# Products of 128 output partitions made as four products on 32 columns of the array each

## The edit

`product` makes each product as four, on 32 columns of the weights each, which write 32 output partitions each. The two scatter stages, which called the matmul themselves, now go through it. The transposes, and the matmuls that were on 32 rows or 32 columns, stay as they are.

```diff
+        strips = [slice(j, j + 32) for j in range(0, P, 32)]
+
         def product(dst, pairs):
+
             for n, (a, c) in enumerate(pairs):
-                last = nc.tensor.matmul(dst, a, c, start=(n == 0), stop=(n == len(pairs) - 1))
+                for j in strips:
+                    last = nc.tensor.matmul(dst[j], a[:, j], c, start=(n == 0), stop=(n == len(pairs) - 1))
             return last
...
                 for e in range(2):
                     t = 2 * pr + e
-                    last = nc.tensor.matmul(dst[:, e * D:(e + 1) * D], sel_t[:, t * P:(t + 1) * P], att[:],
-                                            start=True, stop=True)
+                    last = product(dst[:, e * D:(e + 1) * D], [(sel_t[:, t * P:(t + 1) * P], att[:])])
                 last.then_inc(done["scat"], 1)
```

## What the kernel has to compute

```python
# x: (8, 512, 256), ctx: (8, 1024, 256), mask: (8, 512, 1024); 16 heads of 16
q, k, v = heads(layernorm(x) @ w_q.T), heads(ctx @ w_k.T), heads(ctx @ w_v.T)
a = softmax(where(mask, -1e9, q @ k.T / 4))
x = x + merge(a @ v) @ w_o.T

y = layernorm(x)
_, idx = top_k(y @ w_router, 128)
s = y[idx]
q, k, v = heads(rmsnorm(s, g1) @ W_qkv.T)
s1 = s + merge(softmax(causal(q @ k.T / 4)) @ v) @ W_out.T
h = rmsnorm(s1, g2)
out = s1 + (silu(h @ W1.T) * (h @ W2.T)) @ W3.T
x = x + y.at[idx].set(out)
```

## Where the time went without the edit

| | |
|---|---|
| median of 3 runs | 990.09 us (987.76 to 990.77) |
| the profiled execution, its own time | 990.22 us |
| span of the profile | 988.5 us |
| granted TensorE clock, mean | 0.993 of full speed |
| TensorE matmuls busy | 928.7 us, 94%, 6144 records |
| TensorE weight loads busy | 380.7 us, 39%, 6149 records |
| VectorE busy | 340.5 us, 34% |
| ScalarE busy | 575.0 us, 58% |
| GpSimd busy | 78.8 us, 8% |

### Its profile

How to read it: one execution, slowest core, us unless ns; L and a number is a source line. 1 busy time by engine, 2 the same in 40 slices (tenths; PEclk the granted TensorE clock), 3 DMA queues, 4 the chain that set the end, 5 groups by cost and what they waited for, 6 DMA issues and landing times. The chain is left out here.

```text
span 988.5 us, 16927 instructions
## 1 busy us (share of the span) xinstructions
PE 928.7 (94%) x6144; PEld 380.7 (39%) x6149; DVE 340.5 (34%) x886; ACT 575.0 (58%) x653; POOL 78.8 (8%) x130
## 2 busy tenths in 40 slices
PE   7999999999999999999999999999999999899864
PEld 3333233444334433444334433334334342334444
DVE  2122136232543227331453215331263315321631
ACT  2566756565566656665575656666666656675010
POOL 4000100010100101110000101001001100010010
PEclk9999999999999999999999999999999999999997
DMA  4140200020010200020010200002000000000000
GB/s 165 58 161 1 70 1 22 23 70 23 9 36 1 71 22 23 22 68 24 2 43 2 70 23 22 23 1 70 22 1 22 29 22 1 23 2 22 1 1 24
DMA packets 23757, 31.94 MB, mean 32 GB/s; under 512 B 1102, under 2 KB 20856, under 8 KB 23672
## 3 DMA queue, kind: packets, MB, share of 16 engines
q1 hardware_dynamic: 23672, 30.81, 9.4%
HBM read 26.61 MB, written 4.19 MB: 31 GB/s over the span
## 5 line engine op out<-in xcount | busy, mean ns | idle before, releaser
L463 ACT ACTIVATE probs<-pair_bank 128x1024 f32<-128x1024 f32 x512 | 496.2, 1021 | 290.3 <-ACTq L462 290.3
L433 PE MATMUL pair_bank<-q_sb,k_sb 32*128 32x512 f32 x2048 | 293.5, 641 | 12.4 <-PEq L431 12.2
L452 PE MATMUL o_bank<-probs,va 128*32 128x512 f32 x2048 | 273.0, 604 | 3.0 <-PEq L446 1.8
L433 PEld LDWEIGHTS pair_bank<-q_sb,k_sb 32*128 32x128 f32 x2048 | 82.1, 183 | 125.4 <-issue 121.2
L452 PEld LDWEIGHTS o_bank<-probs,va 128*32 128x32 f32 x2048 | 40.7, 108 | 195.0 <-issue 117.1
L248 PE MATMUL m_bank<-wv_sb,ctx_in 128*128 128x256 f32 x256 | 64.5, 395 | 0.0
L541 DVE STREAM_TRANSPOSE o_blk<-o_bank 128x512 f32<-128x512 f32 x32 | 22.9, 717 | 111.8 <-DVEq L540 111.8
L248 PE MATMUL m_bank<-ctx_in,wk_sb 128*128 128x512 f32 x120 | 59.5, 618 | 0.0
L248 PEld LDWEIGHTS m_bank<-wv_sb,ctx_in 128*128 128x128 f32 x256 | 46.3, 191 | 31.2 <-issue 26.2
L582 DVE TENSOR_SCALAR va<-m_bank,valid 128x256 f32<-128x256 f32 x64 | 28.0, 479 | 85.6 <-DVEq L576 85.6
L248 PEld LDWEIGHTS m_bank<-hid_t,w 128*128 128x128 f32 x360 | 43.7, 196 | 24.9 <-issue 24.9
(11 more groups left out here) (168 smaller groups left out, 672.1 us busy)
## 6 DMA issues: line engine op xcount, KB each, us to landing
ctx_in<-in_ctxT SPq DMA_DIRECT2D x8, 1024.0 KB, 7.4
x_in<-in_x SPq DMA_DIRECT2D x8, 512.0 KB, 3.9
x<-in_x SPq DMA_DIRECT2D x8, 512.0 KB, 3.8
mask_in<-in_mask SPq DMA_DIRECT2D x8, 512.0 KB, 3.8
out_dram<-out_sb SPq DMA_DIRECT2D x8, 512.0 KB, 2.8
mask_row<-in_mask SPq DMA_DIRECT2D x8, 128.0 KB, 5.2
wqkv<-in_wqkvT SPq DMA_DIRECT2D x1, 768.0 KB
w<-in_w1T SPq DMA_DIRECT2D x1, 682.0 KB
```

The costliest lines, as they stand in the source:

```text
L433: last = nc.tensor.matmul(pair_bank[pairs[r // 2]][:, r % 2], key_tile(b, s, r), query_tile(b, s, r), start=True, stop=True)
L452: last = nc.tensor.matmul(o_bank[32 * r:32 * r + 32], va[b % 2][:, t, HV * h:HV * h + 32], probs[s % 2][:, r], start=(t == 0), stop=(t == ...
L463: nc.scalar.activation(probs[s % 2][:, 2 * e:2 * e + 2, :], pair_bank[p][:], ACT.Exp, scale=HD ** -0.5).then_inc(s_free[p], 1)
```

## A guess before measuring

TensorE was taken to bound the kernel. 167 stages in the loop at 0.18 us gave 30 us, less 6 us returning as waits: 990 - 24 = 966 us, 8 in 10 between 954 and 986.

## Measured

The kernel now needs 2.7% less time.

The changed kernel takes 962.63 us, the median of 4 runs (961.86 to 963.80), beside 989.69 us of the kernel before (987.76 to 990.77). The ratio is 0.9733, with a 95% interval of 0.9718 to 0.9749: 2.7% faster, 27 us.

What follows compares the result with a forecast made beforehand.

Steps and rivals of the forecast that it cites:

- That TensorE bounds the kernel and stages sit in its chain: Whole kernel: TensorE's matmuls busy 928.7 of 988.5 us; products sit between a step's values and the next step's scores.
- The gain per stage: Values plus product stage, start to start: 1.87 us with pv against 2.05 with wout, so 0.18 us cheaper in strips.
- How the gain is made up: Of 0.18 us a stage, 0.10 lies in the values ahead, which need not drain before their successor.
- What comes back as waits: Part of the loop's 30 us gain returns as waits on other engines; 6 us taken off.
- the two waits that the prediction named: The gather waiting for a selection made on other engines, already 10.0 us, and steps without a stage waiting for ScalarE.
- The total: Whole kernel: 990 - 24 = 966 us.
- That the last batch's tail gains nothing: After the loop, the last batch's tail is a chain of latencies and gains nothing.
- The way to slower, issue or weight loading of four times the instructions: Long runs of strips bound by issue or weight loading, plus a few instruction fetch stalls: about 1005 us; slower given 0.13.

## Review

### Why the prediction was right in direction and size, and where its terms differ

The main cause: the values (the attention's probabilities times V) are made in tiles of 128 rows by 32 columns, and a product on the whole array behind them was a change of tile shape. TensorE let the values' last pass (four records side by side, each on 32 columns) run out and then loaded the new weights in the open. With the products in the same shape their weights are loaded behind the values' last pass. That is worth 0.19 to 0.23 us for each stage, about 0.11 of it before the first load and 0.10 for the load, less some 0.02 at the way out. When only the first product of each stage was put in strips, the values ahead got their 0.11 us, but the change of shape stood inside the stage and the kernel took 993.51 us. When one product on the whole array was added ahead of each stage of the changed kernel, it took 51.6 us more than with the same product added in strips. Why a change of shape costs 0.11 us before the load is not shown.

- **That TensorE bounds the kernel and stages sit in its chain** held: its busy time fell by 31.9 us and the profiled span by 26.5.
- **The gain per stage** was forecast as 0.18 us, read from one stage that was already in strips (pv, the attention of the selected tokens) beside one on the whole array with as many columns (wout). Measured were 0.19 us on wout, 0.20 on most stages and 0.23 on those of 128 columns. It does not go with the columns, so multiplying by the number of stages was the right sum: 167 x 0.18 = 30 us forecast, 32.3 us of busy time saved up to the last batch's last values.
- **How the gain is made up** was told in part only: the prediction said that the values need not drain, or run out, before their successor, and named 0.10 us for it. The other half, on the stage's own side, it read off without a cause. It is the first weight load, which was in the open. With two strips of 64 columns, a third shape, the drain was back (values 0.99 us) but the load was shorter, and the kernel took 979.42 us: over a third of the gain was kept. That run had been expected to lose all of it, and the expectation missed for this reason.
- **What comes back as waits** was put at 6 us; TensorE's idle time up to the last values grew by 7.2 us. Of the two waits that the prediction named, that of the scores for ScalarE's exponentials grew by 1.7 us and that of the gather by 0.2. The largest it did not name: six times the values wait until VectorE has emptied their bank, 5.2 us where it was 1.8. Stages that wait for inputs or their bank make up most of the rest.
- **The total** came nearer than its terms, and that was partly luck: the gain was forecast 2.3 us too small and the waits 1.2 us too small, and these offset each other, 24 us forecast beside 25.1 up to the last values.
- **That the last batch's tail gains nothing** held: from its start to the issue of the last store it took 65.80 us before and 65.85 after. There stages stand beside whole-array transposes, and the gather, from its start to that of the transposes behind it, even lost a little: 1.80 us before (937.63 to 939.43), 1.87 after (912.51 to 914.38). The whole span gained 1.4 us more, behind the issue of the last store, which was 9.75 us from the end before and 8.35 after. With only the first product of each stage in strips it was 8.2, though there as before each stage ends on the whole array; so the shape of the products does not account for it, and its cause is open.
- **The way to slower, issue or weight loading of four times the instructions**, did not come about: strips of one pass start 7 ns apart, and passes of four follow each other at 109 ns at 128 columns, where one on the whole array took 112. An extra product in strips of 128 columns cost 0.22 us where it was added. A longer program was to cost stalls in fetching: 85 packets of instructions were fetched where there were 53, and the one wait inside the loop for which the profile shows no cause was 0.5 us, where it had been 0.7.

The Trainium skill, "TensorEngine Tiling (Array Packing)", section "Tiling Modes", says that a change of tiling mode drains TensorE, and a mere change of tile does not. The traces agree: the first load of another shape starts 0.11 us after the values' last pass has streamed, that of the same shape 0.01 us after the pass has begun.

The Trainium skill, "TensorE: Matmul & The Clock Gate", section "LDWEIGHTS (loading the stationary operand)", gives a load as its columns divided by 1.2 in ns; by that figure the load in the open is an estimated 107 ns on 128 columns and 53 on 64. The traces agree on what a load in the open adds: the first matmul's record is 0.10 us longer than later ones on the whole array, and 0.05 us longer on 64 columns. The load records themselves are longer than that, 196 ns in the mean on 128 columns, 137 on 64 and 111 on 32, and grow by 0.8 to 0.9 ns a column.

### What to carry to other kernels

Where a kernel mixes packed and full products on TensorE, count the changes of tile shape in its order of work, and not the matmuls: each that was spared was worth about 0.2 us here, and products that could do without strips were cheaper in strips because their neighbours were in strips. The price is best read off a place where both cases stand in one trace, from start to start, with the weight loads beside the matmuls. Strips of another width than the neighbours' (64 columns beside 32) kept little over a third of the gain, and a change moved from the entry into the stage kept nothing.

An engine that is busy a third of the time can still hold up the one that was made faster. VectorE did the same work in the same time (340.5 and 340.8 us busy), but the six waits of the values for it grew from 1.8 to 5.2 us; in the one looked at, it came to the values' bank straight from selecting tokens, with 0.19 us idle in between.

### What was not expected of the hardware

Cutting a product in four costs nothing inside a run of such products: four f32 matmul records on 32 columns each stream the same 256 columns in 216 ns together, as one on the whole array does in 215, though weight loads and matmuls are four times as many. A weight load for the same rows and columns that are streaming is hidden, as long as the shape is the same: in the changed kernel the load for the next pass of a strip starts 2 ns after the matmul on that strip, and the passes still follow each other in 216 ns.
